# Two softmax layers: an order of products for each layer, V placed anew, and the first 512 tokens' output work beside the last block

## The edit

There is one order for each softmax layer. Its generator now adds 720 ns to PE for each V product behind a max bank, and in layer 0 2600 ns to VectorE behind block 0's maxima. In layer 0 V of tiles 0 to 5 follows one tile later than Q and K, and V of tiles 6 and 7 goes behind max banks 12 and 13 (block 1). In layer 1 V of tiles 0 to 3 is made ahead of the attention, in banks 4 to 7, and V of tiles 4 to 7 behind max banks 2, 5, 8 and 14. Behind the second score of step 44 of the 48, PE transposes the first 512 tokens' output and ScalarE copies it. A part of the output product of these tokens (layer 0: half of one quarter; layer 1: the first low-rank product) is put ahead of the last block's "out", and the rest behind it is ordered so that each product stands where another engine works on the next one's operand. ScalarE's and VectorE's programs are put in the same order; the parts that only do this are partly left out here.

```diff
@@ -73,7 +73,10 @@
 RING = 3
 
 
-def attention_order():
+V_BEHIND = ({12: 6, 13: 7}, {2: 4, 5: 5, 8: 6, 14: 7})
+
+
+def attention_order(l):
 
 
     hop = 200.0
@@ -140,11 +143,13 @@
             b = in_ring("max", banks, k * (w / 2.4 + 14 + 58 * (ch == qt // 4)))
             dve = max(dve, pe + hop) + 157 + 1.04 * k * w
             freed[b] = dve + hop
+            pe += 720 * (banks in V_BEHIND[l])
             banks += 1
             if banks == BANKS_END[blk]:
                 if c == 1:
                     dve += 250
                 maxima.append((dve + (1700 if blk else 200), blk))
+                dve += 2600 * (l == 0 and blk == 0)
         elif what == "rowmax":
             blk = maxima.pop(0)[1]
             b = in_ring("rowmax", blk, 80)
@@ -181,8 +186,8 @@
     return order
 
 
-ORDER = attention_order()
-V_BEHIND = (1, 3, 5, 7, 9, 14, 17, 20)
+ORDER = [attention_order(l) for l in range(2)]
+AHEAD = 44
 
 
 def build(nc, a, out):
@@ -342,6 +347,14 @@
 
             return w if l == 0 else w % 4
 
+        def att_bank(k, half, dt):
+
+            return ((6, 7, 0, 1) if k == 0 else (0, 1, 6, 7))[2 * half + dt]
+
+        def wo_bank(k, u):
+
+            return ((2, 3, 4, 5) if k == 0 else (0, 1, 4, 5))[u]
+
         block = ctx.enter_context(nc.Block())
@@ -496,28 +509,27 @@
                     m = pe.matmul(dst, spin[0:3, 0:P], bias[:, b0:b0 + c1 - c0], start=False, stop=True)
                 return m
 
-            def attention_transposes(k):
-                for u in range(4):
-                    half, dt = divmod(u, 2)
-                    pe.wait_ge(S["att_w"], 8 * k + (4 * half + 4 if k == 0 else 8))
+            def attention_transposes(k, half):
+                for dt in range(KC):
+                    pe.wait_ge(S["att_w"], 8 * k + (4 * half + 4 if k == 0 or half == 0 else 8))
                     for j in range(4):
-                        m = pe.transpose(bank[(6, 7, 0, 1)[u]][:, j * P:(j + 1) * P],
+                        m = pe.transpose(bank[att_bank(k, half, dt)][:, j * P:(j + 1) * P],
                                          att[:, 4 * half + j, dt * P:(dt + 1) * P], ident[:, :])
                     m.then_inc(S["att_t"], 1)
 
-            def out_projection(k):
-                for u in range(4):
-                    half, dt = divmod(u, 2)
-                    pe.wait_ge(S["at_e"], 4 * k + 2 * half + 2)
-                    for kc in range(KC):
-                        m = pe.matmul(bank[2 + u][:, :], woT[k][:, kc, dt * P:(dt + 1) * P],
-                                      attT[k][:, kc, half * HALF:(half + 1) * HALF],
-                                      start=kc == 0, stop=kc == KC - 1)
+            def out_projection(k, u, kcs=range(KC)):
+                half, dt = divmod(u, 2)
+                pe.wait_ge(S["at_e"], 4 * k + 2 * half + 2)
+                for kc in kcs:
+                    m = pe.matmul(bank[wo_bank(k, u)][:, :], woT[k][:, kc, dt * P:(dt + 1) * P],
+                                  attT[k][:, kc, half * HALF:(half + 1) * HALF],
+                                  start=kc == 0, stop=kc == KC - 1)
+                if kc == KC - 1:
                     m.then_inc(S["wo_m"], 1)
 
-            def update(r):
-
-                for v in range(4):
+            def update(r, first=0, last=4):
+
+                for v in range(first, last):
                     pe.wait_ge(S["ysem"], 4 * r + 2 * (v // 2) + 2)
                     if v >= 2:
                         pe.wait_ge(S["x_upd"], 4 * r + v - 1)
...
@@ -696,14 +710,17 @@
                 pe.wait_ge(S["ln_hl"], 8 + 2 * (t // 4) + 2)
                 if t >= 2:
                     pe.wait_ge(S["rp_t2"], 8 + t - 1)
+                token_major(t, bank[4 + 2 * (t % 2)][:, :], 0, 512, 4 * D).then_inc(S["pj"], 1)
+
+            def project_v(t):
+                if t >= 2:
                     pe.wait_ge(S["vp_e"], t - 1)
-                token_major(t, bank[4 + 2 * (t % 2)][:, :], 0, 512, 4 * D).then_inc(S["pj"], 1)
                 token_major(t, bank[5 + 2 * (t % 2)][:, 0:D], 512, 768).then_inc(S["vj"], 1)
 
             def spread_transposes(half):
                 pe.wait_ge(S["rp_add"], 8 + 4 * half + 4)
                 if half:
-                    pe.wait_ge(S["vp_e"], 8)
+                    pe.wait_ge(S["vp_e"], 6)
                 for w in range(4 * half, 4 * half + 4):
                     dt, is_k = (w // 2) % 2, w % 2
                     for j in range(4):
@@ -713,18 +730,37 @@
 
             for t in range(5):
                 project(t)
+                if t:
+                    project_v(t - 1)
             spread_transposes(0)
             for t in range(5, 8):
                 project(t)
+                if t < 7:
+                    project_v(t - 1)
             pe.wait_ge(S["ln_f"], 12)
             idle(8, 0)
             spread_transposes(1)
 
 
+            def low_rank_out(half):
+                pe.wait_ge(S["at_e"], 8 + 2 * half + 2)
+                for kc in range(KC):
+                    m = pe.matmul(bank[(4, 2)[half]][0:96, :], woa[:, kc, :],
+                                  attT[2][:, kc, half * HALF:(half + 1) * HALF], start=kc == 0, stop=kc == KC - 1)
+                m.then_inc(S["z_m"], 1)
+
+            def low_rank_in(half):
+                pe.wait_ge(S["h_ok"], 2 * half + 2)
+                tok = slice(half * HALF, (half + 1) * HALF)
+                for kc in range(KC):
+                    m = mm3(bank[half][0:96, :], a_hi[:, kc, :], a_lo[:, kc, :], h_hi[:, kc, tok], h_lo[:, kc, tok],
+                            kc == 0, kc == KC - 1)
+                m.then_inc(S["ha_m"], 1)
+
             def attention(l):
                 pe.wait_ge(S["sp_r"], 8 * l + (8 if l else 4))
                 if l == 0:
-                    pe.wait_ge(S["vp_e"], 8)
+                    pe.wait_ge(S["vp_e"], 6)
                 pe.wait_ge(S["const_ok"], 1)
 
                 def bank_free(before):
...
@@ -758,10 +794,9 @@
                             if diag:
                                 m = pe.matmul(b[:, w - P:w], identb[:, :], tri[:, :], start=False, stop=True)
                         m.then_inc(S["p1_s"], 1)
-                        if i in V_BEHIND and l == 1:
-                            t = V_BEHIND.index(i)
-                            if t:
-                                pe.wait_ge(S["vp_e"], 8 * l + t)
+                        if i in V_BEHIND[l]:
+                            t = V_BEHIND[l][i]
+                            pe.wait_ge(S["vp_e"], 8 * l + t)
                             token_major(t, bank[3][:, 0:D], 512, 768).then_inc(S["vj"], 1)
                     elif what == "rowmax":
                         n = len(BLOCKS) * l + i
...
@@ -790,6 +826,9 @@
                                 m = pe.matmul(bank[4 + 2 * at[0] + j][:, 0:P], tri[:, :], identb[:, :],
                                               start=False, stop=True)
                         m.then_inc(S["s2"], 1)
+                        if i == AHEAD and at[0] == 1:
+                            pe.wait_ge(S["att_w"], 8 * (l + 1) + 7)
+                            attention_transposes(l + 1, 0)
                     elif what == "value":
                         blk, gp, c, kt = STEPS[i]
                         n = 2 * (len(STEPS) * l + i)
@@ -806,6 +845,10 @@
                         m.then_inc(S["pv"], 2)
                     elif what == "out":
                         n = 8 * l + i
+                        if n == 7:
+                            out_projection(1, 0, (0,))
+                        elif n == 15:
+                            low_rank_out(0)
                         pe.wait_ge(S["ob"], n + 1)
                         bank_free(at[1])
                         for j in range(4):
@@ -814,9 +857,13 @@
                 pe.wait_ge(S["p1_mx"], len(BANKS) * (l + 1))
 
             attention(0)
-            attention_transposes(1)
-            out_projection(1)
-            update(2)
+            out_projection(1, 0, (1,))
+            attention_transposes(1, 1)
+            out_projection(1, 1)
+            out_projection(1, 2)
+            update(2, 0, 2)
+            out_projection(1, 3)
+            update(2, 2, 4)
 
             pe.wait_ge(S["ld_raw2"], 64)
             pe.wait_ge(S["a_rep_ok"], 2)
@@ -856,24 +903,15 @@
                             h_hi[:, kc, tok], h_lo[:, kc, tok], kc == 0, kc == KC - 1)
                 m.then_inc(S["qt"], 1)
             pe.wait_ge(S["rb_ok"], 2)
+            for t in range(4):
+                token_major(t, bank[4 + t][:, 0:D], 512, 768).then_inc(S["vj"], 1)
             attention(1)
-            attention_transposes(2)
-            pe.wait_ge(S["at_e"], 12)
             pe.wait_ge(S["ab"], 2)
-            for half in range(2):
-                pe.wait_ge(S["h_ok"], 2 * half + 2)
-                tok = slice(half * HALF, (half + 1) * HALF)
-                for kc in range(KC):
```

(67 more changed lines are left out.)

## The program it belongs to

```python
# L1_attn: softmax layer 0
q = _rope(proj(Wq, bq)); k = _rope(proj(Wk, bk)); v = proj(Wv, bv)
att = jnp.einsum('bhqd,bhkd->bhqk', q, k) / scale
att = jax.nn.softmax(jnp.where(causal, att, -jnp.inf), axis=-1)
y = jnp.einsum('bhqk,bhkd->bhqd', att, v).transpose(0, 2, 1, 3).reshape(b, t, e)
y = jnp.einsum('bte,fe->btf', y, Wo) + bo            # x = x + ga * y
# L1_ffn: softmax layer 1
attn = _attention(_rmsnorm(hidden_states, ln1_w), Wq, Wk, Wv, Wo)
mod = MOD_SCALE * jnp.tanh(attn @ A)
h = _rmsnorm(residual, ln2_w)
gate_pre = h @ W_in_base.T + mod * (h @ A) @ B
return residual + (_silu(gate_pre) * (h @ W_up_base.T)) @ W_down.T
```

## Baseline

| what | before |
|---|---|
| median of 3 runs | 702.7 us (701.01 to 704.89) |
| the profiled execution's own time | 703.12 us |
| its span in the profile | 701.4 us |
| TensorE (PE) busy | 648.1 us, 92% of the span |
| VectorE (DVE) busy | 457.6 us, 65% |
| ScalarE (ACT) busy | 335.0 us, 48% |
| GpSimd (POOL) busy | 149.5 us, 21% |
| the chain that ended last, by engine | PE 49%, issue 22%, POOL 12%, DVE 9% |

### One profiled run, no edit

How to read it: one execution, slowest core, us unless ns; L and a number is a source line. 1 busy time by engine, 2 the same in 40 slices (tenths; PEclk the granted TensorE clock), 3 DMA queues, 4 the chain that set the end, 5 groups by cost and what they waited for, 6 DMA issues and landing times.

```text
span 701.4 us, 10655 instructions
## 1 busy us (share of the span) xinstructions
PE 648.1 (92%) x3959; PEld 406.6 (58%) x3965; DVE 457.6 (65%) x970; ACT 335.0 (48%) x531; POOL 149.5 (21%) x194
## 2 busy tenths in 40 slices
PE   4999989999999879799999998879999999899996
PEld 3566647777777746455444434457553443268884
DVE  5658796777777378788988701567889886242223
ACT  5325243333333333345557684562565567843332
POOL 3001223555555801120000000031100001003331
PEclk9999799999999999999999999999999999999999
DMA  8602310000000001866000000048540000040001
GB/s 271 222 0 91 109 66 0 24 22 23 1 0 1 0 1 52 174 182 139 2 2 2 1 2 1 0 122 240 110 75 2 3 2 2 30 151 1 0 1 60
DMA packets 36415, 38.34 MB, mean 55 GB/s; under 512 B 4034, under 2 KB 35292, under 8 KB 36108
## 3 DMA queue, kind: packets, MB, share of 16 engines
q1 hardware_dynamic: 36364, 37.67, 19.8%
HBM read 30.11 MB, written 7.34 MB: 53 GB/s over the span
## 4 chain that ended last, share of the span: by engine, by line
PE 49%; issue 22%; POOL 12%; DVE 9%; ACT 3%; DMA 3%; SPq 1%; POOLq 0%; DVEq 0%; ACTq 0%
PE psum L756 9%; POOL it_lo L1642 9%; PE psum L803 9%; PE psum L787 7%; PE psum L468 4%; PE psum L470 3%; PE psum L469 3%; POOL wd L1621 2%; PE psum L759 2%; PE psum L790 2%; DVE mx L1324 2%; PE psum L584 1%; SPq L351 1%; DVE x L1247 1%; PE psum L496 1%
## 5 line engine op out<-in xcount | busy, mean ns | idle before, releaser
L983 ACT ACTIVATE pt<-psum 128x1024 f32<-128x1024 f32 (+1 forms) x192 | 147.7, 812 | 86.8 <-PE psum L790 57.7
L1324 DVE TENSOR_REDUCE mx<-psum 128x1 f32<-128x512 f32 (+3 forms) x216 | 132.3, 664 | 16.1 <-PE psum L756 8.1
L756 PE MATMUL psum<-kr,qr 96*128 96x512 bf16 (+3 forms) x384 | 108.0, 334 | 7.6 <-DMA kr<-parts_scratch 3.2
L787 PE MATMUL psum<-qr,kr 99*128 99x512 bf16 (+3 forms) x384 | 97.5, 327 | 1.5 <-ACT pt L983 1.3
L1642 POOL TENSOR_TENSOR it_lo<-it,it_hi 128x512 fp32r<-128x512 f32 x48 | 67.2, 1401 | 146.5 <-ACT it_hi L1035 144.8
L803 PE MATMUL psum<-pt,vp 128*32 128x512 f32 (+3 forms) x768 | 81.7, 498 | 0.0
L756 PEld LDWEIGHTS psum<-kr,qr 96*128 96x128 bf16 x384 | 36.2, 99 | 68.6 <-DVE mx L1324 30.1
L1035 ACT CAST it_hi<-it 128x512 fp32r<-128x512 f32 x48 | 30.0, 625 | 95.7 <-DVE it L1401 95.7
L468 PE MATMUL psum<-h_hi,wf_hi 128*128 128x512 f32 x192 | 75.4, 393 | 0.2 <-issue 0.2
L469 PE MATMUL psum<-h_lo,wf_hi 128*128 128x512 f32 x192 | 74.8, 390 | 0.0
L470 PE MATMUL psum<-h_hi,wf_lo 128*128 128x512 f32 x192 | 74.8, 390 | 0.0
(11 more groups left out here) (201 smaller groups left out, 1083.1 us busy)
## 6 DMA issues: line engine op xcount, KB each, us to landing
parts_scratch<-parts SPq DMA_DIRECT2D x12, 384.0 KB, 4.4
qr<-parts_scratch SPq DMA_DIRECT2D x16, 192.0 KB, 3.0
kr<-parts_scratch SPq DMA_DIRECT2D x16, 192.0 KB, 3.7
qr<-parts_scratch SPq DMA_DIRECT2D x16, 128.0 KB, 3.1
kr<-parts_scratch SPq DMA_DIRECT2D x16, 128.0 KB, 3.7
wmod<-in_L_wmod SPq DMA_DIRECT2D x1, 1536.0 KB, 6.1
parts_scratch<-qr SPq DMA_DIRECT2D x4, 384.0 KB, 5.3
x<-in_L_attn_x SPq DMA_DIRECT2D x2, 512.0 KB, 4.0
```

What stands on the lines that cost most here:

```text
L756: m = pe.matmul(b, qr[0:PARTS_ROWS, c, h, (qt - 4 * c) * P:(qt - 4 * c + 1) * P], kr[0:PARTS_ROWS, ch, h, 0:w], start=True, stop=not diag)
L787: m = pe.matmul(bank[4 + 2 * at[0] + j][:, 0:w], kr[0:PARTS_ROWS + 3, kt // 4, h, (kt % 4) * P:(kt % 4 + 1) * P], qr[0:PARTS_ROWS + 3, c, ...
L983: act.activation(pt[:, n % 4, :, 0:w], psum[:, b:b + 2, 0:w], ACT.Exp, scale=0.25).then_inc(S["ex"], 1)
L1324: dve.tensor_reduce(dst, bank[at[0]][:, 0:k * w].rearrange("p (k w) -> p k w", k=k), AX, ALU.max).then_inc(S["p1_mx"], 1)
```

## Timing with the edit

The kernel now needs 0.8% less time.

The change makes the kernel 0.8% faster: ratio to the kernel before 0.992, 95% interval 0.9893 to 0.9946, median 698.1 us beside 702.6 us. The page of its first profile shows an execution with an unusually low clock (0.969, span 705.2 us), so I read a second profile, with a span of 698.4 us and a mean clock of 0.978. (For before the two are 701.4 us and 0.985.)

A forecast was written before the change was run, and what follows sets the result against it. TensorE was taken to set the time where the change acts, with gains from filling its waits. The terms 1.2 + 3 + 2 + 2 = 8.2 us turned 702.7 into 694.5 us, range 690.5 to 699.7 us.

The forecast's parts named there:

- one term, set at 0: Both softmax layers: the new orders of products themselves change the time by about 0.
- the other four: Layer 0's projections 1.2 us, layer 1's start 3 us, layer 0's tail 2 us, layer 1's tail 2 us.
- The projections of layer 0: Ahead of layer 0's attention: fewer V products before the first split and the attention, 1.2 us of 1.6 gained.
- this bound: Projections of layer 0: VectorE's rope bounds the last tiles, so 1.2 us of the 1.6 counts.
- The start of layer 1: Start of layer 1: four V products, about 3 us, fill the 3.2 us DMA wait; 3 us gained after VectorE's part.
- the clock should drop less: Start of layer 1: the clock, 0.92 in that stretch, should drop less since TensorE does not stand idle.
- The tails: Ends of both layers: 2 us net each; in layer 0 3.3 us less, 1.3 us back for ScalarE's two copies.
- The rival way to a slower kernel: Last blocks' exponentials wait; inserted pieces stall each layer's ScalarE-bound last steps 3 us; 706 us; slower given 0.03.

## Afterwards

### Why the prediction came out as it did

The forecast was 8.2 us less, 694.5 us in a range of 690.5 to 699.7; the measured ratio of 0.992 is 5.6 us less, and the median 698.1 us. The direction and the range held. The sum was too large by 2.6 us by the ratio and by 3.8 us by the medians, and one term, set at 0, explains that: it measured 4.4 us of loss. Of the other four, two were forecast too large, one too small and one right by two errors that cancel, so that their sum, 8.2 us beside 7.8 measured, came out so near by luck in part.

**The main cause of the gain: TensorE's waits are filled.** No product was taken away, and yet four stages got shorter by 7.8 us together in one profile after the change beside one before it. The output work of the first 512 tokens, put amid and right behind the last block, gives 2.0 us in layer 0 and 3.0 us in layer 1. With that work alone on top of the kernel before these two stages were shorter by the same 2.0 and 3.0 us, and the kernel ran at 0.9933 of its time. V placed anew, alone, gave 0.7 us in layer 0 and 2.4 us in layer 1, and 0.9943. The least certain of the four is the start of layer 1: over the profiles with the change's layer 1 it is 0.8 to 2.1 us shorter than before.

**What took part of it back: the new order of products in softmax layer 0, which the prediction took as 0.** This is the step that failed. With everything of the change but this order the kernel ran at a median of 695.4 us (four executions), beside 699.5 for the whole change and 704.0 for the kernel before, and layer 0 from its first maximum to step 24 took 81.8 us as before, beside 86.2 us with the new order. With the order alone on the kernel before it was 0.9% slower (interval 0.6 to 1.2%); of the 6.9 us that its profile was longer by, 4.3 lie up to step 24 and 2.9 in the two tails, where the clock fell for an unknown reason (the start of layer 1 was 0.2 us shorter). The new order gives the first score after 17 max banks (each one piece of scores whose maxima VectorE reduces) instead of 21, and has 56 instead of 61 of them made by step 12. The exponentials start 2.4 us earlier, counted from the first maximum. But block 4, the first of the last 512 tokens, has its first score behind max bank 80 in both lists, and the banks left over are reduced at the very place where all else waits for them: from the end of step 12's exponentials to that of step 16's it took 18.27 us instead of 13.71. VectorE's own work there grew from 12.6 to 16.2 us. Layer 0 up to step 16 is 3.2 us longer. Reading the two lists of products would have shown this ahead of time: 11 max banks stand between the last value step of block 3 and the first score of block 4, where 5 stood. An order in between, with the first score just as early, leaves 7 of them, and the stretch took 15.64 us, a part of a fall of the clock included.

**The clock made the loss larger.** Behind that wait, with 3 and then 5 matmuls in windows of 2 us, the granted clock fell from 1.00 to 0.50 (from 2.4 to 1.2 GHz) for 6.8 us, and the stage behind it, step 16 to 24, took 23.56 us instead of 22.33. The clock fell at this place in all four profiles with more than 5 banks left over and in none of the four with 5. At a mean clock of 1.00, 0.97, 0.96, 0.93 and 0.89 this same stage took 22.33, 23.17, 23.56, 24.30 and 25.28 us. The timeline after shows what a pair of 512-column score products costs at the lower level:

```profile
348.82 0.63 PE L792 MATMUL psum<-kr,qr 96*128 96x512 bf16 x1
349.25 1.06 PE L823 MATMUL psum<-qr,kr 99*128 99x512 bf16 x2
350.10 1.06 PE L792 MATMUL psum<-kr,qr 96*128 96x512 bf16 x2
```

Two such products take 1.06 us here and one starts 0.43 us after the other, where in the kernel before, at full clock, two such products start 0.22 us apart (344.11 and 344.33 us). The Trainium skill, "TensorE: Matmul & The Clock Gate", section "HAM oscillation — how this bites in real kernels", describes a kernel whose TensorE waits for a DMA in each turn of its loop: each wait throttles it, and the next piece starts at the lower clock. This trace agrees in that the work behind the wait ran at 0.50; here it is one fall and not one in each turn, TensorE waited for VectorE, and it did so in pieces of at most 0.4 us between single matmuls (343.36 to 345.77 us).

**The projections of layer 0** were to give 1.2 us and gave 0.7 (32.71 to 32.02 us). It comes at the second tile, whose Q and K no longer stand behind the first tile's V: VectorE's idle time ahead of that tile's rope fell from 1.27 to 0.55 us. Of the two V products moved behind the attention's max banks nothing more comes, because the last three tiles hang on VectorE. In the profile after:

```profile
277.65 0.68 DVE L1266 TENSOR_TENSOR t<-psum,rope_c 128x512 f32<-128x512 f32 x1
278.25 0.83 DVE L1286 SCALAR_TENSOR_TENSOR qk<-t 128x512 f32<-128x512 f32 x1
279.01 0.74 DVE L1279 TENSOR_TENSOR t<-psum,rope_s 128x256 f32<-128x256 f32 x2
279.67 0.68 DVE L1266 TENSOR_TENSOR t<-psum,rope_c 128x512 f32<-128x512 f32 x1
...
281.87 0.69 DVE L1266 TENSOR_TENSOR t<-psum,rope_c 128x512 f32<-128x512 f32 x1 [0.26 <-PE psum L509]
```

These rows follow one another without a gap but the last of 0.26 us, and before the change it was 0.23 us. The prediction named this bound and still counted half a microsecond across it.

**The start of layer 1** was to give 3 us, with the clock falling less. It gave 2.1 us. The wait for the DMA did fall from 3.18 to 0.64 us. The clock fell all the same, later: before it fell when that wait ended, afterwards behind the next wait, which no V product covers:

```profile
482.97 0.24 PE L805 MATMUL psum<-identb,m 128*48 128x128 bf16 x1 [1.37 <-POOL m L1725]
483.13 0.40 PE L792 MATMUL psum<-kr,qr 96*128 96x256 bf16 x1
```

The second row is a product of 256 columns that took 0.27 us two microseconds before. So the stretch's clock is 0.92 both times, and the sub-step "the clock should drop less" is wrong. How much of the missing 0.9 us is due to it, and how much to VectorE's maxima, no run separates; in the other profiles with the same layer 1 this stage took 53.98 to 54.71 us instead of 53.42, with the fall at other places.

**The tails** were to give 2 us each, net of what two copies cost among the last exponentials. In layer 0 it was 2.0, but by two errors that cancel: the part behind the last exponential became 2.8 us shorter and not 3.3, and the copies, 1.27 us of ScalarE, made the way from step 44 to step 47 only 0.77 us longer and not 1.3. In layer 1 it was 3.0 us: the other low-rank operand's products (two of about 1.5 us, the first at 614.48 to 615.96 us) fell into the waits for "out" and for the copies, and the MLP's first product follows the last low-rank one at once, at 619.75 us. This term was too small by a microsecond.

The rival way to a slower kernel, that the new orders make the last blocks' exponentials wait and the inserted pieces stall each layer's last steps by 3 us, named the right part. It named the wrong place and size: the last blocks' steps are the same to 0.01 us in both kernels (step 24 to 44: 48.99 and 48.98 us), the loss lies at block 4, and with 4.4 us up to step 24 it is less than the 7.8 us that the four shorter stages bring in. The inserted pieces cost the last steps 0.77 us in each layer.

### What to carry to other kernels

When a list of work is put in a new order, count at each point that waits for all of something (here block 4's maxima) how much of the slow engine's work is left behind the last thing that overlaps it. What is put off to let something else start earlier comes back there in full length (6 banks more left over, 3.6 us more of VectorE's work). Work moved into a measured wait of the bounding engine is worth at most the wait, and no more than what the next engine on the path leaves. And filling one wait does not keep the clock up when another follows: at the start of layer 1 a wait of 3.2 us became one of 0.6 us, and the clock fell behind the next one instead.

### What the runs showed of the hardware

That TensorE shows as busy for 2.00 of 2.00 us between 347 and 353 us, with 5 to 7 matmuls per window instead of some 20, at the clock of 0.50: the busy share says little of how much it does (the 20 are in part smaller products). The Trainium skill, "Perfetto Trace Analysis", section "Identifying the Most-Contended Engine", says that matmul occupancy is no good measure of how near a kernel is to the peak, and to use the share of peak operations and the weight loads' share instead. Here the weight loads do tell a part of it (0.65 to 0.72 us of 2 in these windows, 1.00 to 1.50 in those around 333 to 339 us).

Falls of the clock moved between profiles. The same start of layer 0 had a fall of 3.4 us in one profile and of 6.8 in another (the order with 7 banks left), and equal stages differed by 1.4 us through it (32.71 and 34.08 us ahead of the first maximum, with V as before). A comparison by single spans would have misread three kernels here: the change with the old order in layer 0 has the same span as the whole change (698.4 us), and the output work alone (702.2 us) and the order with 7 banks left (701.9 us) have longer ones than before (701.4 us), though the medians of all three are lower than those of the kernels they stand beside here. The lengths of stages that had no fall agreed within 0.05 us.
